# Experts' first product with its columns on partitions in plain fp32, and second weights loaded in the state-space stage

**Profiler page.** The page is one execution under the profiler, slowest core; times in us unless marked ns, Lnnn a source line. Parts: engine busy times, 40 slices in busy tenths (PEclk is TensorE's granted clock), DMA queues, the critical chain, the costliest instruction groups (busy, mean ns, idle before and its releaser), DMA issues. The chain is left out here.

```text
span 628.8 us, 11806 instructions
## 1 busy us (share of the span) xinstructions
PE 520.4 (83%) x3467; PEld 452.6 (72%) x3467; DVE 359.6 (57%) x1116; ACT 242.8 (39%) x579; POOL 222.8 (35%) x332
## 2 busy tenths in 40 slices
PE   4999879959989612999999999997687842999995
PEld 3667768847877502899999999995576741889994
DVE  2466538887999796444545454442456643445543
ACT  1368756664675250222222222222535541222230
POOL 1144500004977420212121221203777313466541
PEclk9999859988999755999999999997579985899998
DMA  9992000005232260131131311111335321122210
GB/s 263 244 205 50 2 0 2 0 2 145 83 104 71 73 276 7 39 95 39 53 87 47 92 45 45 40 37 40 88 88 158 99 78 33 49 65 63 64 52 19
DMA packets 39766, 47.84 MB, mean 76 GB/s; under 512 B 5633, under 2 KB 33618, under 8 KB 39586
## 3 DMA queue, kind: packets, MB, share of 16 engines
q1 hardware_dynamic: 32754, 33.48, 19.1%
q0 software_dynamic: 6000, 12.30, 7.2%
q10 hardware_dynamic: 960, 1.38, 0.8%
HBM read 31.56 MB, written 10.32 MB: 67 GB/s over the span
## 5 line engine op out<-in xcount | busy, mean ns | idle before, releaser
L1469 ACT ACTIVATE hidden_room<-psum 128x768 f32<-128x768 f32 x57 | 46.2, 811 | 206.6 <-PE psum L1429 193.7
L1380 POOL DMA_INDIRECT rows_in<-x,token x57 | 56.2, 986 | 176.3 <-PE psum L1407 155.3
L1513 DVE TENSOR_TENSOR rows_turned<-psum,rows_turned 128x128 fp32r<-128x128 f32 x57 | 16.6, 292 | 122.4 <-ACT rows_turned L1462 93.8
L1451 PE MATMUL psum<-w_proj,hidden_room 128*128 x468 | 82.6, 326 | 1.1 <-DVE hidden_room L1504 1.1
L1451 PEld LDWEIGHTS psum<-w_proj,hidden_room 128*128 128x128 f32 x468 | 75.1, 190 | 1.4 <-issue 1.3
L1429 PE MATMUL psum<-w_fc_high,rows_turned 128*128 x234 | 64.1, 356 | 8.1 <-DVE w_fc_low L1476 8.0
L1504 DVE COPY hidden_room<-psum 128x512 f32<-128x512 f32 x114 | 58.4, 552 | 3.5 <-PE psum L1438 0.9
L1438 PE MATMUL psum<-const,hidden_room 128*128 128x128 f32 x342 | 47.7, 276 | 0.9 <-ACT hidden_room L1469 0.9
L705 PE MATMUL psum<-w_fc_high 97*128 (+3 forms) x192 | 47.9, 413 | 0.6 <-PEq L401 0.6
L1429 PEld LDWEIGHTS psum<-w_fc_high,rows_turned 128*128 128x128 f32 x234 | 39.3, 192 | 12.3 <-issue 8.7
L788 DVE SCALAR_TENSOR_TENSOR conv_out<-psum,param,conv_out 128x496 f32<-128x496 f32 (+2 forms) x60 | 41.6, 715 | 8.0 <-ACT conv_out L727 6.6
(11 more groups left out here) (279 smaller groups left out, 1112.1 us busy)
## 6 DMA issues: line engine op xcount, KB each, us to landing
xbc_tile<-xbc SPq DMA_DIRECT2D x16, 320.0 KB, 2.8
w_proj<-in_w_proj SPq DMA_DIRECT2D x1, 4608.0 KB, 14.5
y<-rows_out SPq DMA_DIRECT2D x39, 96.0 KB, 1.6
sz<-in_x SPq DMA_DIRECT2D x16, 192.0 KB, 7.3
w_fc_low<-in_w_fc SPq DMA_DIRECT2D x2, 1536.0 KB, 30.8
w_fc_low<-in_w_fc SPq DMA_DIRECT2D x1, 2304.0 KB, 17.6
w<-in_w SPq DMA_DIRECT2D x3, 576.0 KB
x<-xf_tile SPq DMA_DIRECT2D x16, 96.0 KB, 1.6
```

What stands on the lines that cost most here:

```text
L1380: nc.gpsimd.indirect_dma_start(out=x[:, t.odd, 0:D], out_offset=None, in_=src, in_offset=bass.IndirectOffsetOnAxis(ap=tile_token[:, t.i:t. ...
L1451: last = nc.tensor.matmul(ps_y, ht[:, t.odd, ch, :], w_down[:, bass.ds((e * HC + ch) * D, D)], start=ch == 0, stop=ch == HC - 1)
L1469: act.activation(hid[:, t.odd, :], ps_h[t.odd], gelu).then_inc(act_done, 1)
L1513: nc.vector.tensor_tensor(xt[:, t.odd, REST, :], ps_x[:, 0, :], xt[:, t.odd, FIRST, :], ALU.subtract).then_inc(x_low, 1)
```

**Starting point.**

| what | value |
|---|---|
| median of 3 runs (lowest to highest) | 624.76 us (622.01 to 624.86) |
| profiled execution: its own time, its span | 630.95 us, 628.8 us |
| TensorE matmul busy | 520.4 us, 83% of the span |
| VectorE, ScalarE, GpSimd busy | 359.6, 242.8, 222.8 us |
| mean granted TensorE clock | 0.899 |
| TensorE busy in 300 to 350 us (first experts) | 50.00 of 50 us, clock 1.00 |
| TensorE busy in 200 to 250 us (dispatch) | 17.33 of 50 us, clock 0.62 |
| TensorE busy in 550 to 600 us (second experts) | 49.65 of 50 us, clock 1.00 |

**Task.**

```
# layer 0: 8 experts, each token goes to the best 2; 192 -> 768 -> 192
top_p, top_i = top_k(softmax(x @ w_gate), 2)
h = gelu_tanh(x @ w_fc[:, :, top_i]);  o = sum(top_p * (h @ w_proj[top_i]))
# layer 1: 3 experts, each sequence of 32 tokens goes to the best one; with biases
h = gelu(x @ W1[e] + b1[e]);  out = score * (h @ W2[e] + b2[e])
```

**Modification.** The first product now has the weights as the stationary operand and the turned rows as the moving one, so its result has the hidden columns on partitions; the hidden tile is no longer turned or copied. It is one plain fp32 product: six pieces over the first 128 of the 192 input columns, and six over the last 64, of which three take their weights and rows from partitions 0 to 63 and three from 64 to 127, in turn. VectorE copies the tile's expert weights (1152 columns, 1158 with the bias) into one of two buffers. The making of high and low parts is gone in all stages, as are the rows of bias; the second feed-forward's bias goes in with the gelu, in six activations. The turned rows and the output have two PSUM banks each. w_proj is loaded in eight parts in the state-space stage.

```diff
 def experts(...):
-    terms = [(REST, HIGH, 0, P), (FIRST, LOW, 0, P), (ONES, LOW, 1, LEFT + 2) if biased else (STACK, LOW, 1, P), (FIRST, HIGH, 0, P), (STACK, HIGH, 1, P)]
-    pieces = [(512, HID - 512), (0, 512)]
 ...
         def up(t):
-            for at, width in pieces:
-                for x_part, w_part, block_of, k in terms:
-                    last = nc.tensor.matmul(ps_h[t.odd][:, at:at + width], xt[0:k, t.odd, x_part, :],
-                                            w_up[w_part][0:k, bass.ds((e * 2 + block_of) * HID + at, width)], ...)
+            pe.wait_ge(w_set, t.i + 1)
+            pe.wait_ge(x_out, t.i + 1)
+            need(pe, act_done, HC * (t.i - 1))
             for ch in range(HC):
+                nc.tensor.matmul(ps_h[t.odd][ch // HALF][:, ch % HALF, :], w_now[:, t.odd, ch * P:(ch + 1) * P], xt[:, t.odd, 0, :], start=ch % HALF == 0, stop=False)
+            for ch in range(HALF):
+                for half in range(2):
+                    at = slice(half * LEFT, half * LEFT + LEFT)
+                    done = nc.tensor.matmul(ps_h[t.odd][half][:, ch, :], w_now[at, t.odd, HID + ch * P:HID + (ch + 1) * P], xt[at, t.odd, 1, :], start=False, stop=ch == HALF - 1)
 ...
-        def turn_hidden(t):
-                last = nc.tensor.transpose(ps_t[ch // 4][:, (ch % 4) * P:(ch % 4 + 1) * P], hid[:, t.odd, ch * P:(ch + 1) * P], c["ident"])
 ...
-        pipelined(pe, n_tiles, [(4, down), (3, turn_hidden), (2, up), (1, turn_rows)], 5, straight=True)
+        pipelined(pe, n_tiles, [(1, turn_rows), (2, up), (3, down)], 4, straight=True)
 ...
     def vector(dve):
-        def low_weights(e):
-            nc.vector.tensor_tensor(split.of_expert(m.w_fc_low, e), split.of_expert(m.w_fc, e), split.of_expert(m.w_fc_high, e), ALU.subtract)
+        def take_weights(t):
+            e = dve.value_load(tile_expert[0:1, t.i:t.i + 1], min_val=0, max_val=n_exp - 1)
+            nc.vector.tensor_copy(w_now[:, t.odd, :], w_up[:, bass.ds(e * width, width)]).then_inc(w_set, 1)
 ...
-        def take_hidden(t):
-                nc.vector.tensor_copy(ht[:, t.odd, chunks, :], ps_t[n]).then_inc(t_out, 1)
-        def low_rows(t):
-            nc.vector.tensor_tensor(xt[:, t.odd, REST, :], ps_x[:, 0, :], xt[:, t.odd, FIRST, :], ALU.subtract)
 ...
+        pipelined(dve, n_tiles, [(0, repeat_last), (1, take_weights), (3, take_rows)], 4, straight=True)
 def state_space(...):
             def _(sp):
+                def load_next(t):
+                    if t.i < E1:
+                        of_one = slice(t.i * HC * D, (t.i + 1) * HC * D)
+                        sp.dma_start(weights.w_proj[:, of_one], dram["w_proj"][:, of_one]).then_inc(weights.w_proj_loaded, 16)
-                pipelined(sp, TILES, [(8, store), (0, copy_tile)], 12)
+                pipelined(sp, TILES, [(8, store), (0, copy_tile), (2, load_next)], 12, straight=True)
 ...
-                def high_weights(t):
-                        act.activation(m.w_fc_high[:, of_one], m.w_fc[:, of_one], ACT.Identity).then_inc(m.w_fc_high_ready, 1)
```

More of the change, by code:

```diff
@@ L155, in build @@
         m.parts_at = -(-nc.sbuf_base // 32) * 32
-        m.w_fc_high = ctx.enter_context(nc.sbuf_tensor("w_fc_high", [P, E1 * 2 * HID], F32R))
+        m.arena = ctx.enter_context(nc.sbuf_tensor("arena", [P, ARENA], F32R))
+        w = ExpertMemory(nc, ctx, m)
         with ExitStack() as early:
@@ L161, in build @@
             project_in(nc, dram, m, s, banks)
-            state_space(nc, dram, m, s, ps)
+            state_space(nc, dram, m, s, w, ps)
             nc.clear_and_free_semaphores(s.semaphores)
@@ L165, in build @@
         with ExitStack() as late:
-            w = ExpertMemory(nc, late)
             with ExitStack() as first:
-                w.hold_first(nc, first)
                 room = first.enter_context(nc.sbuf_tensor("hidden_room_1", [P, 4 * HID], F32))
-                routed = pair_dispatch(nc, m, banks, w, first, room)
-                run = experts(nc, m, ps, 1, E1, T1, first, room, m.expert1, m.token1, routed, dram["x1"], dram["y1"], [m.w_fc_high, m.w_fc_low], w.w_proj, None,
-                              ACT.Gelu_apprx_tanh, (w.w_proj_loaded, 16), split=w, dram=dram)
+                routed = pair_dispatch(nc, m, banks, first, room)
+                run = experts(nc, m, ps, 1, E1, T1, first, room, m.expert1, m.token1, routed, dram["x1"], dram["y1"], m.w_fc, w.w_proj, None,
+                              ACT.Gelu_apprx_tanh, ((m.w_fc_loaded, 16 * STACK_LOADS), (w.w_proj_loaded, 16 * E1)), load_next=lambda sp, t: w.load_next(sp, t, dram))
                 dispatch_and_run(nc, routed, run)
-            w.hold_second(nc, late, m)
             linear_attention(nc, dram, m, w, ps)
@@ L178, in build @@
                 routed = sequence_dispatch(nc, m, banks, second)
-                run = experts(nc, m, ps, 2, E2, T2, second, room, m.expert2, m.token2, routed, dram["x2"], dram["out"], [w.w1_high, w.w1_low], w.w2, w.b2,
-                              ACT.Gelu, (w.w2_loaded, 16 * (E2 + 1)), merge=(dram["h4"], m.score_slot, m.out_row))
+                run = experts(nc, m, ps, 2, E2, T2, second, room, m.expert2, m.token2, routed, dram["x2"], dram["out"], w.w1, w.w2, w.b2,
+                              ACT.Gelu, ((w.w1_loaded, 16 * (STACK_LOADS + 1) * E2), (w.w2_loaded, 16 * (E2 + 1))), merge=(dram["h4"], m.score_slot, m.out_row))
                 dispatch_and_run(nc, routed, run)
@@ L228, in __init__ @@
         self.w_gate = sb("w_gate", [HD, 2, E1])
-        self.w_fc_low = sb("w_fc_low", [P, E1 * 2 * HID], F32R)
-        self.w_fc = self.w_fc_low[:, :].bitcast(F32)
+        self.w_fc = sb("w_fc", [P, E1 * UP])
         self.w_qkv = sb("w_qkv", [HD + 1, 2, QKV])
-        self.w_fc_high_ready = ctx.enter_context(nc.semaphore("w_fc_high_ready"))
         self.gate = sb("gate", [P, TILES, 2])
@@ L267, with __init__ @@
 STACK_LOADS = 4
-E1_EARLY = 5
 LOAD_AT = (4, 12, 20)
+UP = HID * 3 // 2
+ARENA = E1 * HC * D + 2 * (NH * P + 3 * DI)
 def load_stacked(sp, to, rows, n_exp, loaded):
-    to = to.rearrange("p (e c h) -> p e c h", e=n_exp, c=2)
+    to = to.rearrange("p (e h) -> p e h", e=n_exp)[:, :, 0:UP]
     rows = rows.rearrange("p (e c h) -> p e c h", e=n_exp, c=2)
[L276 to L280, removed]
-class ExpertMemory:
[L286 to L289, removed]
+    over, half = P - HD, HID // 2
+    sp.dma_start(to[0:HD, :, 0:HID], rows[:, :, 0, :]).then_inc(loaded, 16)
+    sp.dma_start(to[HD:P, :, 0:HID], rows[0:over, :, 1, :]).then_inc(loaded, 16)
+    for n in range(2):
+        sp.dma_start(to[n * LEFT:(n + 1) * LEFT, :, HID:], rows[over:HD, :, 1, n * half:(n + 1) * half]).then_inc(loaded, 16)
+class ExpertMemory:
+    def __init__(self, nc, ctx, m):
+        place = Placed(nc, m.parts_at)
+        self.w_proj = place("w_proj", [P, E1 * HC * D])
+        self.state_space_at = place.at
+        self.w1 = place("w1_b1", [P, E2 * (UP + HC)])
+        over_first = Placed(nc, m.parts_at)
+        self.w2 = over_first("w2", [P, E2 * HC * D])
+        self.b2 = over_first("b2", [P, E2 * D])
         self.w_proj_loaded = ctx.enter_context(nc.semaphore("w_proj_loaded"))
@@ L292, in __init__, with load_next @@
         self.w2_loaded = ctx.enter_context(nc.semaphore("w2_loaded"))
[L294 to L310, removed]
+    def load_next(self, sp, t, dram):
+        if t.i in LOAD_AT:
+            e = LOAD_AT.index(t.i)
+            of_one = slice(e * 2 * HID, (e + 1) * 2 * HID)
+            at = e * (UP + HC)
+            load_stacked(sp, self.w1[:, at:at + UP + HC], dram["w1"][0:HD, of_one], 1, self.w1_loaded)
+            sp.dma_start(self.w1[:, at + UP:at + UP + HC], dram["w1"][HD:HD + 1, e * 2 * HID:e * 2 * HID + HID].rearrange("a (c p) -> p (a c)", p=P),
+                         allow_slow_non_contiguous=True).then_inc(self.w1_loaded, 16)
 class SsmMemory:
@@ L324, in hold_inputs @@
     def hold_inputs(self, m):
-        self.arena = m.w_fc_high
+        self.arena = m.arena
         split = 4 * N_TOK
         self.ut_parts = self.arena[0:HD + 1, 0:split].rearrange("p (w h n) -> p w h n", w=2, h=2)
-        self.w_parts = self.arena[0:HD + 1, split:].rearrange("p (w h n) -> p w h n", w=2, h=2)
+        self.w_parts = self.arena[0:HD + 1, split:split + 2 * 2 * (NIN - NH)].rearrange("p (w h n) -> p w h n", w=2, h=2)
     def semaphore(self, name):
@@ L407, in _ @@
                 sp.dma_start(m.const[:, m.n_early:], dram["const"][:, m.n_early:]).then_inc(m.loaded, 16)
-                load_stacked(sp, m.w_fc, dram["w_fc"], E1, m.w_fc_loaded)
+                load_stacked(sp, m.w_fc[:, :], dram["w_fc"], E1, m.w_fc_loaded)
                 sp.dma_start(m.w_qkv[0:HD, :, 0:3 * D], dram["w_qkv"].rearrange("(c p) n -> p c n", p=HD)).then_inc(m.w_qkv_loaded, 16)
@@ L793, in _, with state_space @@
                     superblock(j)
-def state_space(nc, dram, m, s, ps):
+def state_space(nc, dram, m, s, weights, ps):
     with ExitStack() as ctx:
@@ L810, in state_space @@
```

(153 more changed lines are left out.)

46 lines of the change are left out of this document (3 added, 43 removed).

**Effect.** Faster: a run takes 3.4% less time than it did.

| | before | changed |
|---|---|---|
| median of 5 runs (lowest to highest) | 624.86 us (622.01 to 625.58) | 611.0 us (605.32 to 638.78) |
| ratio, 95% interval | 1 | 0.966 (0.960 to 0.972) |
| profiled execution, its span | 630.95, 628.8 us | 605.32, 603.2 us |

Of six executions of the changed kernel four are disturbed and take 610.4 to 638.8 us; the ratio leaves them out and rests on the other two, 601.18 and 605.32 us, and by it the changed kernel takes 0.966 x 624.86 = 603.6 us.

A forecast was written before the change was run, and what follows sets the result against it. It took both expert stages as bound by TensorE, without a gap at full clock. 624.8 us less 17 (tiles) and 9 (start) gave 599 us, range 584 to 626; linear attention's 2 us gain stood against 2 us back for w_proj.

The forecast's parts named there:

- a gain of 17 us in the tiles: Both expert stages: 0.3 us less on each of 57 tiles, 17 us less in all.
- Bound by TensorE, without a gap, in the experts: Both expert stages: TensorE sets the time, running without a gap at full clock; VectorE and ScalarE keep room beside it.
- A full fp32 pass: First product in the experts: 0.11 us per pass of 128 columns; six full pieces are twelve passes, 1.31 us.
- Half-height passes, those over 64 partitions, side by side: First product's six half pieces: twelve passes alternating between array halves, neighbours run side by side, 0.068 us each instead of 0.11.
- A tile falls from 4.60 to about 4.29 us: Expert tile: 0.66 us of turning the hidden tile goes, the first product is made anew; 0.3 us less per tile.
- The start, 9 us: Start of first experts: VectorE's 13.5 us of low parts goes, gathered-row wait and weight copy come; gain 9 us.
- The weight copy: Start of first experts: copying 1152 columns takes about 1.3 us, at the pace of 1536 in 1.69 us.
- Linear attention, 2 us: Linear attention: it loses its weight splitting, a gain of perhaps 2 us.
- State space, 2 us back for the w_proj loads: State-space stage: w_proj loads share the queue with the tile copies, a loss of perhaps 2 us.
- The strongest way to the other side: Experts: half pieces' weight loads go one after another, no overlap; tile 4.79 us, total 628 us; slower overall given 0.12.

**Why the kernel got faster, and why the prediction came out near.**

The changed kernel takes 0.966 of the time before, about 21 us less. The main cause is the work that no longer stands ahead of the experts' first product: 11.0 of the 25.6 us between the two profiles lie between the start of the first dispatch and that product (29.56 us before, 18.55 after). It was the VectorE subtractions that made the weights' low parts: with eight of them put back alone, the first product starts 29.0 us after the dispatch again, and the ratio goes from 0.966 to 0.990. Where w_proj is loaded is not the cause: loaded beside the dispatch again, the first product starts 18.7 us after the dispatch began, and the ratio is 0.968.

The forecast was 599 us (584 to 626), made of a gain of 17 us in the tiles and 9 us at the start. The total came out near by luck: the larger term was wrong, and gains that nobody had forecast made up for much of it.

- Bound by TensorE, without a gap, in the experts: held. From 300 to 350 us, in the first experts, it is busy in 50.00 of 50 us at a granted clock of 1.00 in the changed kernel as before, with VectorE busy for 15.2 and ScalarE for 13.8 us.
- A full fp32 pass (one of the two matmul instructions of a product) of 128 columns at 0.11 us: held. Twelve take 1.34 us (1.31 forecast).
- Half-height passes, those over 64 partitions, side by side: held, and better than forecast. They were priced from a product that alternates between column halves, at 0.068 us each; the runs give 0.055, half of a full pass. With the lower half's pieces put ahead of the upper half's, a tile takes 0.33 us longer. The Trainium skill, "TensorE: Matmul & The Clock Gate", Part 3, says that small products in distinct row groups run concurrently. This case's traces agree, with 0.055 against 0.11 us.
- "A tile falls from 4.60 to about 4.29 us": this step failed. The tile takes 4.57 us, as before, and the 17 us did not come from it. What was left out is the price of going from full-height to half-height passes and back. Two more changes in a tile with the same passes made it 4.97 us, so a change costs 0.20 us. With no change at all (every pass over 128 partitions) a tile takes 4.85 us, and the full pieces and the second product are back at 1.34 and 1.95 us. Two changes a tile are 0.40 us, and over 57 tiles 23 us: without them the tile would have fallen to 4.17 us, so they cost all that leaving out the turning and running side by side had won. The Trainium skill, "TensorEngine Tiling (Array Packing)", Key Properties, states that "Changing tiling mode (not just tile) drains the TensorE". The trace agrees: the first weight load after a change starts with its pass (304.64 and 304.65 us) and not 0.1 us ahead of it.
- The start, 9 us: the right mechanism, 11.0 measured. The weight copy was put at 1.3 us from the pace of the subtraction; it takes 0.76 us there.
- Linear attention, 2 us: 4.3 us between the two profiles. The weight splitting is gone there too (5.2 us of VectorE and 4.4 us of ScalarE before), but no run tested it alone, and the same stretch varied from 83.6 to 86.7 us among the changed kernel and its variants, against 88.25 before.
- State space, 2 us back for the w_proj loads: 1.45 us between the two profiles. With the loads put beside the dispatch the stage takes 76.9 us, as before (76.8); with the loads in it, it takes 77.3 to 78.4 us in six traces.
- The rest of the difference was not forecast. The first experts, and the second with their dispatch, are 2.25 and 5.5 us shorter although the step is nearly the same. Some 1.5 us of each can be seen in the traces: the kernel before lets TensorE wait 0.47 us for the first gelu, and 1.06 us for VectorE's copy of the last turned hidden tile ahead of the last second product; the changed kernel has neither wait. What the rest is made of is open. 4.0 us lie ahead of the state space, where the change touches only the loads of the first weights. The profiled execution of the kernel before was 6 us above its own median, so these may be no gain at all. Their cause is open.
- The strongest way to the other side, half pieces that do not overlap because their weight loads go one after another: did not happen. Its step of 4.79 us was 0.22 us too long, but the forecast's own step of 4.29 us was 0.28 us too short, so the tile came out nearer to this rival, for another reason.

**What to carry to other kernels.**

Price half-height products with the change of height, not by their passes alone: two changes a tile cost 0.40 us here, against 0.68 us that running twelve passes side by side saved (1.34 less 0.66), so 0.28 us was won. Putting more half-height passes together, so that one pair of changes serves them all, is what these numbers suggest; it was not tried. And look at what stands between the end of one stage and the first product of the next: removing 13.5 us of preparation there was worth 11 us at once, while a new form of the inner loop left its step where it was.

**What the runs showed of the hardware that had not been expected.**

A change between fp32 passes over 128 partitions and passes over 64 cost 0.20 us at a granted clock of 1.00. Beside that, half-height passes that alternate between the halves take 0.055 us each, half of a full-height pass (stretches of 4, 8 and 12 of them take 0.42, 0.65 and 0.86 us). With the same twelve passes ordered half by half, they take 0.33 us more in all, and not the 0.68 more that twelve passes of 0.11 us would; why is open.
